# A recurrence step in which r and l come out of one VectorE scan

### What does this kernel compute?

```python
def _L1_cond_ref(x, h0, Wx, Wh, b):          # here x is (4, 512, 256), h0 is cond (4, 256)
    xW = jnp.einsum('ntd,dh->nth', x, Wx) + b
    def step(prev_h, xw_t):
        next_h = jnp.tanh(xw_t + prev_h @ Wh)
        return (next_h, next_h)
    _, hs = jax.lax.scan(step, h0, jnp.swapaxes(xW, 0, 1))
    return jnp.swapaxes(hs, 0, 1)

x = x + _L0_cond_ref(x, cond_1024, ...)
x = x + _L1_cond_ref(x, cond_1024, L1_cond_Wx, L1_cond_Wh, L1_cond_b)
```

### What does the change do?

ScalarE takes Tanh of a half three times: into `hi_seq` (rounded to bf16, in the upper 16 bits of the even float32 words of a short sequence), into `h_seq` (the full float32, in the odd words), and after both halves a third time into `h_ring`, which the output sums read. The first two write each of the 4 values three times, so that a sequence (hi, h, hi, h, hi, h) stands for each batch. One `tensor_tensor_scan` for each half runs over the 24 words with coefficients (0, 256, -1/256, 256, 1, -1), state = coefficient x state + word, and writes all 24 results as bf16; r stands at place 5 and l at place 3 of each six. The first state has its residues made by three separate operations. The products read hi with a step of 24 bytes and r and l with a step of 12 bytes (4 bytes before; l stood packed at 2). Ahead of the close of half 0 stand 19 products instead of 20, and behind it five instead of four.

```diff
...
+        NSCAN = 6
+        R_AT, L_AT = 5, 3
+        seq = sb("seq", [P, K2, 2, W, NSCAN])
+        h_ring = sb("h_ring", [P, K2, RING, B])
+        h_start = sb("h_start", [P, K2, B])
+        r_start = sb("r_start", [P, K2, B])
+        coef = sb("coef", [P, B, NSCAN])
+        rl_ring = sb("rl_ring", [P, K2, 2, W, NSCAN], BF16)
...
-        h_hi = h_ring[:].bitcast(BF16).rearrange("p k s (b w) -> p k s b w", w=2)[:, :, :, :, 1]
-        h_start_hi = h_start[:].bitcast(BF16).rearrange("p k (b w) -> p k b w", w=2)[:, :, :, 1]
-        r_hi = r_ring[:].bitcast(BF16).rearrange("p k s (b w) -> p k s b w", w=2)[:, :, :, :, 1]
+        hi_seq = seq[:].bitcast(BF16).rearrange("p k q b (c e w) -> p k q b c e w", e=2, w=2)[:, :, :, :, :, 0, 1]
+        h_seq = seq[:].rearrange("p k q b (c e) -> p k q b c e", e=2)[:, :, :, :, :, 1]
+
+        def thrice(ps):
+            return ps.unsqueeze(2).broadcast_to([P, B, NSCAN // 2])
...
-            nc.gpsimd.memset(h_start[:, :, B:W], 0.0).then_inc(pad_ready, 1)
-            nc.gpsimd.memset(r_ring[:, :, :, B:W], 0.0).then_inc(pad_ready, 1)
-            nc.gpsimd.memset(l_ring[:, :, :, B:W], 0.0).then_inc(pad_ready, 1)
-            nc.gpsimd.memset(h_ring[:, :, 0:TS, B:W], 0.0).then_inc(pad_ready, 1)
+            nc.gpsimd.memset(seq[:], 0.0).then_inc(pad_ready, 1)
+            nc.gpsimd.memset(rl_ring[:, :, :, B:W, :], 0.0).then_inc(pad_ready, 1)
+            for e, c in enumerate((0.0, 256.0, -1.0 / 256.0, 256.0, 1.0, -1.0)):
+                nc.gpsimd.memset(coef[:, :, e:e + 1], c).then_inc(pad_ready, 1)
...
-                        nc.scalar.activation(h_ring[:, m, slot(pair, s), 0:B], zt, ACT.Tanh).then_inc(h_ready, 1)
+                        nc.scalar.activation(hi_seq[:, m, (s + 1) % 2, 0:B], thrice(zt), ACT.Tanh).then_inc(hi_ready, 1)
+                        nc.scalar.activation(h_seq[:, m, (s + 1) % 2, 0:B], thrice(zt), ACT.Tanh).then_inc(h_ready, 1)
+                    for m in range(K2):
+                        zt = zbank(s // TS, s % 2, m)[:, B * (s % TS // 2):B * (s % TS // 2 + 1)]
+                        nc.scalar.activation(h_ring[:, m, slot(pair, s)], zt, ACT.Tanh).then_inc(kept, 1)
...
+            def start_residue():
+                for k in range(K2):
+                    dve.wait_ge(h_ready, k + 1)
+                    dve.wait_ge(hi_ready, k + 1)
+                    nc.vector.tensor_tensor(r_start[:, k], h_start[:, k], hi_seq[:, k, 0, 0:B, 0], ALU.subtract).then_inc(
+                        start_step, 1)
+                    dve.wait_ge(start_step, 2 * k + 1)
+                    nc.vector.tensor_copy(rl_ring[:, k, 0, 0:B, R_AT], r_start[:, k]).then_inc(start_step, 1)
+                    dve.wait_ge(start_step, 2 * k + 2)
+                    nc.vector.tensor_tensor(rl_ring[:, k, 0, 0:B, L_AT], r_start[:, k], rl_ring[:, k, 0, 0:B, R_AT],
+                                            ALU.subtract).then_inc(rl_ready, 1)
...
             def residue(pair, s):
-                q = s % 2
                 for k in range(K2):
                     dve.wait_ge(h_ready, 2 * PAIR * pair + 2 * s + k + 1)
-                    nc.vector.tensor_tensor(r_ring[:, k, q, 0:B], state_before(pair, s, k)[:, 0:B],
-                                            state_hi_before(pair, s, k)[:, 0:B], ALU.subtract).then_inc(r_ready, 1)
-                for k in range(K2):
-                    dve.wait_ge(r_ready, 2 * PAIR * pair + 2 * s + k + 1)
-                    nc.vector.tensor_tensor(l_ring[:, k, q, 0:B], r_ring[:, k, q, 0:B], r_hi[:, k, q, 0:B],
-                                            ALU.subtract).then_inc(l_ready, 1)
+                    nc.vector.tensor_tensor_scan(
+                        rl_ring[:, k, s % 2, 0:B, :].rearrange("p b c -> p (b c)"), coef[:].rearrange("p b c -> p (b c)"),
+                        seq[:, k, s % 2, 0:B, :].rearrange("p b c -> p (b c)"), 0.0, ALU.mult, ALU.add).then_inc(
+                        rl_ready, 1)
...
                 for k in range(K2):
-                    pe.wait_ge(h_ready, done + k + 1)
+                    pe.wait_ge(hi_ready, done + k + 1)
                     for m in range(K2):
                         for part in range(NPART):
-                            product(part, k, m, state_hi_before(pair, s, k))
-                pe.wait_ge(r_ready, done + 1)
-                for m in range(K2):
-                    for part in range(2):
-                        product(part, 0, m, r_hi[:, 0, q, :])
-                pe.wait_ge(r_ready, done + 2)
+                            product(part, k, m, hi_seq[:, k, q, :, 0])
+                r = [rl_ring[:, k, q, :, R_AT] for k in range(K2)]
+                l = [rl_ring[:, k, q, :, L_AT] for k in range(K2)]
+                pe.wait_ge(rl_ready, done + 1)
                 for part in range(2):
-                    product(part, 1, 0, r_hi[:, 1, q, :])
-                pe.wait_ge(l_ready, done + 1)
-                product(0, 0, 0, l_ring[:, 0, q, :])
-                pe.wait_ge(l_ready, done + 2)
-                ins = product(0, 1, 0, l_ring[:, 1, q, :], stop=closes)
+                    product(part, 0, 0, r[0])
+                product(0, 0, 0, l[0])
+                product(0, 0, 1, r[0])
+                pe.wait_ge(rl_ready, done + 2)
+                for part in range(2):
+                    product(part, 1, 0, r[1])
+                ins = product(0, 1, 0, l[1], stop=closes)
                 if closes:
                     ins.then_inc(z_ready, 1)
+                product(1, 0, 1, r[0])
+                product(0, 0, 1, l[0])
                 for part in range(2):
-                    product(part, 1, 1, r_hi[:, 1, q, :])
-                product(0, 0, 1, l_ring[:, 0, q, :])
-                ins = product(0, 1, 1, l_ring[:, 1, q, :], stop=closes)
+                    product(part, 1, 1, r[1])
+                ins = product(0, 1, 1, l[1], stop=closes)
                 if closes:
                     ins.then_inc(z_ready, 1)
 
...
```

More of the change, by code:

```diff
@@ L204, in adaptive_lowrank_then_recurrence @@
         xp3_ready = sem("xp3_ready")
+        hi_ready = sem("hi_ready")
         h_ready = sem("h_ready")
-        r_ready = sem("r_ready")
-        l_ready = sem("l_ready")
+        kept = sem("kept")
+        start_step = sem("start_step")
+        rl_ready = sem("rl_ready")
         z_ready = sem("z_ready")
@@ L235, in slot @@
             return (PAIR * pair + s) % RING
[L237 to L241, removed]
         SUMS, TURN, ROWS = 3, 4, 5
@@ L388, in _ @@
             parts(wx_sb, wxp).then_inc(wxp_ready, 1)
-            nc.gpsimd.memset(h_ring[:, :, TS:RING, B:W], 0.0).then_inc(pad_ready, 1)
         @block.scalar
@@ L405, in _ @@
             for m in range(K2):
-                nc.scalar.copy(h_start[:, m, 0:B], bank[7][:, B * m:B * (m + 1)]).then_inc(h_ready, 1)
+                if m == 0:
+                    act.wait_ge(pad_ready, 1)
+                nc.scalar.copy(hi_seq[:, m, 0, 0:B], thrice(bank[7][:, B * m:B * (m + 1)])).then_inc(hi_ready, 1)
+                nc.scalar.copy(h_start[:, m], bank[7][:, B * m:B * (m + 1)]).then_inc(h_ready, 1)
             for k in range(K2):
@@ L561, in _ @@
             spread(b2d, B2, 1).then_inc(b2d_ready, 1)
-            residue(0, 0)
+            start_residue()
+            dve.wait_ge(pad_ready, 8)
             keep_rank(B1, 0)
@@ L594, in output_sum @@
                         x2T[:, k, bass.ds(col0, TC)].rearrange("p (t b) -> p b t", b=B),
-                        h_ring[:, k, slot(in_pair, TS * p):slot(in_pair, TS * p) + TS, 0:B].rearrange("p t b -> p b t"), ALU.add)
+                        h_ring[:, k, slot(in_pair, TS * p):slot(in_pair, TS * p) + TS].rearrange("p t b -> p b t"), ALU.add)
                 last.then_inc(y_ready, 1)
@@ L636, in residues @@
                 if last:
-                    dve.wait_ge(h_ready, 2 * PAIR * (pair + 1) + 2)
+                    dve.wait_ge(kept, 2 * PAIR * (pair + 1))
                     output_sum(1, (PAIR * pair + TS) * B, pair)
@@ L906, in recurrence @@
                     tile, i = 2 * pair + p, s % TS
-                    if first and s == TS + 1:
-                        pe.wait_ge(pad_ready, 5)
                     if not (first and s == 0):
@@ L951, in _ @@
             pe.wait_ge(whp_ready, 1)
-            pe.wait_ge(pad_ready, 4)
+            pe.wait_ge(pad_ready, 8)
             state_products(0, 0)
```

### What did one profiled run look like?

One profiled execution on the slowest core, in us unless ns is written; L12 is line 12 of the kernel. 1 busy time (PEld: TensorE's weight loads), 2 busy tenths in 40 slices (PEclk: granted clock), 3 DMA queues, 4 the chain that ended last, 5 costly groups with the idle time before them and its releaser, 6 DMA issues.

```text
span 526.4 us, 33034 instructions
## 1 busy us (share of the span) xinstructions
PE 504.9 (96%) x14706; PEld 471.7 (90%) x14706; DVE 291.4 (55%) x2272; ACT 175.9 (33%) x1158; POOL 22.2 (4%) x35
## 2 busy tenths in 40 slices
PE   8989999999999999999999999999999999998885
PEld 6569999999999999999999999999999999998884
DVE  2435555555556556555655555555655655565553
ACT  3103333333333333333333333333333333333322
POOL 7350000000000000000000000000000000000000
PEclk7899999999999999999999999999999999999998
DMA  8970000000000000000000000000000000000000
GB/s 278 398 227 4 4 14 4 4 16 4 14 5 14 4 5 14 4 16 4 15 4 14 4 5 14 4 14 4 14 5 4 14 4 14 4 14 4 14 4 12
DMA packets 8115, 16.05 MB, mean 30 GB/s; under 512 B 501, under 2 KB 5925, under 8 KB 7973
## 3 DMA queue, kind: packets, MB, share of 16 engines
q1 hardware_dynamic: 7904, 13.90, 7.9%
q10 hardware_dynamic: 68, 0.05, 0.0%
HBM read 11.85 MB, written 2.10 MB: 26 GB/s over the span
## 4 chain that ended last, share of the span: by engine, by line
PE 94%; ACT 3%; issue 1%; DMA 1%; DVE 1%; SPq 0%; DVEq 0%
PE bank L875 64%; PE bank L795 7%; PE bank L839 4%; PE bank L820 3%; ACT h_ring L462 3%; PE bank L834 2%; PE bank L844 2%; PE bank L825 2%; PE bank L815 2%; PE bank L681 2%; PE bank L804 1%; PE bank L660 1%; DMA x_sb<-in_x 1%; PE bank L674 1%; PE bank L779 1%
## 5 line engine op out<-in xcount | busy, mean ns | idle before, releaser
L875 PE MATMUL bank<-h_ring,whp 128*128 128x52 bf16 x6132 | 244.0, 186 | 13.3 <-ACT h_ring L462 13.3
L544 DVE TENSOR_TENSOR r_ring<-h_ring 128x4 f32<-128x4 f32 x1022 | 136.7, 163 | 207.5 <-ACT h_ring L462 205.0
L462 ACT ACTIVATE h_ring<-bank 128x4 f32<-128x4 f32 x1024 | 142.7, 174 | 320.5 <-PE bank L875 313.4
L875 PE MATMUL bank<-r_ring,whp 128*128 128x52 bf16 x4096 | 220.4, 186 | 0.0
L875 PEld LDWEIGHTS bank<-h_ring,whp 128*128 128x128 bf16 x6132 | 188.8, 96 | 34.5 <-ACT h_ring L462 25.8
L875 PEld LDWEIGHTS bank<-r_ring,whp 128*128 128x128 bf16 x4096 | 174.5, 96 | 0.0
L875 PE MATMUL bank<-l_ring,whp 128*128 128x52 bf16 (+1 forms) x2048 | 157.1, 178 | 0.0
L548 DVE TENSOR_TENSOR l_ring<-r_ring 128x4 bf16<-128x4 f32 x1024 | 136.0, 162 | 0.0
L875 PEld LDWEIGHTS bank<-l_ring,whp 128*128 128x128 bf16 x2048 | 122.2, 96 | 0.0
L795 PE MATMUL bank<-xp,wxp 128*128 128x32 bf16 x1488 | 63.0, 176 | 0.0
L795 PEld LDWEIGHTS bank<-xp,wxp 128*128 128x128 bf16 x1488 | 50.5, 96 | 0.0
(11 more groups left out here) (123 smaller groups left out, 235.0 us busy)
## 6 DMA issues: line engine op xcount, KB each, us to landing
w_sb<-in_L_cond_W SPq DMA_DIRECT2D x16, 512.0 KB, 11.1
out<-o_sb SPq DMA_DIRECT2D x16, 128.0 KB
x_sb<-in_x SPq DMA_DIRECT2D x3, 512.0 KB, 15.5
x_sb<-in_x SPq DMA_DIRECT2D x2, 256.0 KB, 10.1
w_sb<-in_L_cond_W SPq DMA_DIRECT2D x1, 256.0 KB, 2.7
down_sb<-in_L_cond_base_down SPq DMA_DIRECT2D x1, 256.0 KB, 4.7
wh_sb<-in_L_cond_Wh SPq DMA_DIRECT2D x1, 256.0 KB, 10.7
up_sb<-in_L_cond_base_up SPq DMA_DIRECT2D x1, 256.0 KB, 10.9
```

The lines of the kernel that those rows point to most:

```text
L462: nc.scalar.activation(h_ring[:, m, slot(pair, s), 0:B], zt, ACT.Tanh).then_inc(h_ready, 1)
L544: nc.vector.tensor_tensor(r_ring[:, k, q, 0:B], state_before(pair, s, k)[:, 0:B], state_hi_before(pair, s, k)[:, 0:B], ALU.subtract).then_ ...
L875: return nc.tensor.matmul(zbank(p, q, m)[:, col0:col0 + n], whp[part][:, k, P * m:P * (m + 1)], rhs[:, 0:n], start=False, stop=stop, skip_ ...
```

### How long did it take before?

| | before |
|---|---|
| time, median of 2 runs | 527.46 us (527.37 to 527.56) |
| the profiled execution's own time | 528.21 us |
| its span | 526.4 us |
| PE busy | 504.9 us (96%), 14706 matmuls |
| PEld busy | 471.7 us (90%) |
| DVE busy | 291.4 us (55%), 2272 instructions |
| ACT busy | 175.9 us (33%), 1158 instructions |
| mean granted clock of TensorE | 0.983 |
| the chain that ended last | PE 94%, ACT 3%, DVE 1% |

### Faster or slower?

Slower: a run takes 131.8% more time than it did.

The changed kernel takes 1225.17 us (median, 1220.23 to 1230.95) against 529.24 us for the kernel before in the same series: a ratio of 2.318, with a 95% interval of 2.311 to 2.325.

The account below looks back on a forecast made before the run. The 512-step recurrence sets the time, by residues or queued products; with the change, scan end 0.66 + two r products 0.05 + 0.26 to Tanh = 0.97 us a step, 0.03 more, about 14 us in all: 541 us, range 525 to 562.

Parts of the forecast that it names:

- the price of the distant columns: In TensorE's products: reading columns 24 and 12 bytes apart instead of 4 was given no cost in the 541 us.
- The sum: One step of the recurrence: 0.66 + 0.05 + 0.26 = 0.97 us, 0.03 more; over 511 steps about 14 us.
- A tail outside the range: In TensorE's products: twelve slowed by half through distant columns would add 0.15 us a step, giving over 600 us.
- The scan: On VectorE: 24 words at one to two times 0.95 ns an element, 0.18 to 0.21 us.
- The second half's full state: On ScalarE: now the fourth operation, not the second, starting at 0.24 us where it was at 0.11.
- the two scans ended: On VectorE: the scans end about 0.66 us after the first Tanh, where the l pair ended at 0.68.
- the path that the sum took: Scan end at 0.66 us, two r products before the closing one (0.05), then 0.26 to the next Tanh.
- the 0.95 that the prediction worked out for an ordinary operation: On VectorE: 0.95 ns an element, from 0.28 us for 128 elements against 163 ns for 4.

### Why was the prediction wrong?

The prediction was 541 us, with a range of 525 to 562; the changed kernel took 1225 us.

**Main cause.** The change packs six words for each batch (the rounded state and the full state in turn, and what the scan makes of them), so TensorE reads the columns of its moving operand (the state, not the weights) 24 bytes apart for the upper part hi, and 12 bytes apart for the residues r and l. Laid out like that, the kernel before, with its own arithmetic, took 1230.6 us; and the changed kernel with close reads, every operation and wait kept (its hi products read zeros of the padding in place of the state), took 541.3 us. So 684 of the 696 us come with the distance of the reads, the low clock that comes with it included. A product of 52 columns took 26 ns when they lay 2 or 4 bytes apart, 47.5 ns at 8 bytes, 73 at 12, 96 at 16, 92 at 24 and 97 at 32, from start to start. Most of this is paid for padding: the products have 48 columns of zeros beside the four of the state, and without them, at the same distances and about the same low clock (0.528), the changed kernel took 612.1 us. A step of the changed kernel that has no other work behind its products took 2.02 us, where with close reads it took 0.97. The fillers, work of the rest of the program that is put behind a step's products, lost their hiding place as well: with close reads a step takes 0.97 us with them and without, as they run while TensorE would wait; with distant reads TensorE doesn't wait any more, and two float32 fillers bring the step from 2.02 to 2.49 us.

**The step that failed** is the price of the distant columns. The sum left it at nothing: a product started every 0.026 us, as in the kernel before. A tail outside the range allowed for twelve products slowed by half, 0.15 us a step. In the runs all 24 were slowed: the twelve with hi from 27 to 94 ns, a factor of 3.5, ten with r and l to 73 ns, a factor of 2.7, and the two closing ones, of 4 columns, from 25 to 39 ns to 48. No row of the kernel before has a product of 52 distant columns, so nothing there said that the price was nothing; a term without a row was given its friendliest value.

The Trainium skill states the behaviour, in "Advanced Engine Details and Errata", section "SBUF Cachelines": the memory has lines of 16 bytes, and accesses that each go to another line pay a penalty. By that rule the change would be slower, and the runs agree with it at 12 to 32 bytes. The same section asks for two hits on a line to hide the latency; here 8 bytes, two columns to a line, already took 47.5 ns against 26, and the measurement decides.

**A second effect was not seen at all: the granted clock.** It stayed at 1.2 GHz from 38.6 us on. In both kernels it fell at 38 to 39 us; in the kernel before it was back by 41.6 us. It isn't the main cause: the distant hi products took 92 ns at 2.4 GHz and 94 at 1.2, and the kernel cut to 4 columns ran at a clock of 0.528 in 612 us. It does cost in the fillers. With hi 8 bytes apart, and r and l at 12, the changed kernel ran at either clock by turns: at both, the twelve r and l products of a step took 0.79 us, and hi products 48 and 50 ns, but two float32 fillers took 0.31 us at 2.4 GHz and 0.57 at 1.2, and steps with such a pair took 1.68 and 1.95 us. The changed kernel has 242 such steps at 1.2 GHz; with 0.27 us for each, 0.12 for 30 steps with one float32 filler, and 0.01 to 0.02 for the others, that is about 75 of the 684 us, an estimate. The rest, some 610 us, the reads would cost at the full clock too; no kernel ran there with all of them distant. Why the clock stays low under distant reads is not shown: the same layout brought it down in the kernel before as well (0.509, before 0.983).

**What was right.** With the reads close, the rest of the sum can be tested: a step of 0.97 us and 541.3 us, as forecast for step and total (0.03 us over 511 steps is 15 us and not 14, so the sum would have given 543). The scan took 208 ns (forecast 180 to 210). The second half's full state was started 0.21 us after the first Tanh (forecast 0.24), and the two scans ended 0.64 us after it (forecast 0.66); TensorE then waited for the second of them, which is the path that the sum took. The scan's 20 additional elements cost 45 ns beyond the 163 of a subtraction of 4, if the fixed part of both is the same: about 2.2 ns each, against the 0.95 that the prediction worked out for an ordinary operation. That agrees roughly with the Trainium skill, "DVE: opcode table, instruction layouts, handler registers and perf-mode slots", section "6. Datapath and trigger behaviour", which says that the built-in scan runs at half throughput.

### What carries over to other kernels?

Before changing how an operand is packed, look at the step at which TensorE reads it, and multiply by all columns, padding included: a layout that saves an operation of 0.2 us on VectorE can cost 22 products 46 to 67 ns each. If no row shows the price of an access pattern, that term is open, and belongs in the range or is measured first in a kernel that changes the layout alone. A low granted clock beside a busy TensorE can be a symptom: compare one product at both clocks before blaming it.

### What did the runs show of the hardware?

The price of distant columns fits one number. 52 columns touch 26 pieces of 16 bytes at a step of 8, 39 at 12, and 52 at 16, 24 and 32; the times from start to start (47.5, 73, 96, 92 and 97 ns) divided by these are 1.83, 1.87, 1.85, 1.77 and 1.87 ns. At 4 bytes it would be 13 pieces, 24 ns, an estimate below the 26 ns measured, so the close reads may already be near that limit; this was not tried. The price hardly moved with TensorE's clock: at 24 bytes 92 ns at 2.4 GHz and 94 at 1.2, at 12 bytes twelve r and l products took 0.79 us at both, at 8 bytes 48 and 50 ns. A product with 52 close columns went from 27 to 46 ns.

TensorE can be busy 99% of a span and be granted half of its clock (0.512 on average). It was granted 0.991 with 52 close columns, 0.704 with r and l distant and hi at 8 bytes, 0.512 with all distant, and 0.528 with 4 distant columns in place of 52: no run had 4 columns and close reads, so what the padding alone does for the clock stays open.

Short operations of ScalarE followed each other in 0.06 to 0.08 us (300.60 to 300.67, with 12 elements written) although each lasts 0.18 to 0.20 us.
